# Re-ordered layer transitions, bias masks moved to GpSimd and a re-ordered end in a two-layer masked attention kernel

**Trace summary.** One profiled execution on the slowest core, in us unless ns is written; L12 is line 12 of the kernel. 1 busy time (PEld: TensorE's weight loads), 2 busy tenths in 40 slices (PEclk: granted clock), 3 DMA queues, 4 the chain that ended last, 5 costly groups with the idle time before them and its releaser, 6 DMA issues. The chain is left out here.

```text
span 167.7 us, 4190 instructions; the slowest of 8 cores (164.1 to 167.7 us)
## 1 busy us (share of the span) xinstructions
PE 147.4 (88%) x1660; PEld 84.8 (51%) x1660; DVE 128.6 (77%) x247; ACT 118.7 (71%) x209; POOL 51.4 (31%) x64
## 2 busy tenths in 40 slices
PE   7857899999999747993878989999999999999890
PEld 2431232233356326572332776767767677676660
DVE  1359697999999948667154899977989798979743
ACT  3266898899987947666132877888969986998522
POOL 7600035664553894995700000010002100210020
PEclk9999999999999995699555799999999999999997
DMA  4999980999300000000001000020000100010002
GB/s 138 235 148 127 255 149 0 150 140 157 62 4 0 4 0 4 0 2 8 8 7 44 2 0 4 0 63 4 2 4 0 35 0 4 2 35 0 0 4 62
DMA packets 8323, 7.80 MB, mean 47 GB/s; under 512 B 2416, under 2 KB 6512, under 8 KB 8304
## 3 DMA queue, kind: packets, MB, share of 16 engines
q0 software_dynamic: 4976, 3.93, 18.4%
q1 hardware_dynamic: 3328, 3.61, 7.7%
HBM read 10.42 MB, written 0.52 MB: 65 GB/s over the span
## 5 line engine op out<-in xcount | busy, mean ns | idle before, releaser
L722 DVE SCALAR_TENSOR_TENSOR stage<-psum,clip_mask 128x1024 f32<-128x1024 f32 x32 | 37.8, 1216 | 4.0 <-issue 2.0
L972 ACT ACTIVATE ring<-stage 128x1024 f32<-128x1024 f32 x32 | 33.7, 1053 | 10.1 <-DVE stage L722 10.1
L1010 ACT ACTIVATE stage<-stage,row_max 128x1024 f32<-128x1024 f32 x32 | 36.5, 1149 | 3.6 <-DVE row_max L803 3.0
L813 DVE CUSTOM_DVE_ANT_0 stage<-psum,bias_mask 128x1024 f32<-128x1024 f32 x28 | 33.2, 1221 | 5.4 <-issue 4.4
L527 PEld LDWEIGHTS psum<-ident,stage 128*128 128x128 f32 x256 | 28.2, 143 | 12.4 <-ACT stage L1010 9.1
L527 PE MATMUL psum<-ident,stage 128*128 128x128 f32 x256 | 32.9, 282 | 0.0
L1020 ACT ACTIVATE ring<-psum 128x512 f32<-128x512 f32 x34 | 18.4, 596 | 10.8 <-PE psum L527 10.8
L433 PE MATMUL psum<-q,k 32*128 32x128 f32 (+2 forms) x256 | 19.3, 420 | 4.9 <-DVE stage L722 4.6
L1129 POOL TENSOR_TENSOR context_sum<-context_sum,scaled 128x512 f32<-128x512 f32 x11 | 14.1, 1283 | 29.3 <-DVE scaled L731 29.1
L1166 POOL TENSOR_TENSOR spread_inv<-inv_sum,ones 128x256 f32<-128x256 f32 (+1 forms) x5 | 2.6, 527 | 65.0 <-DVE inv_sum L832 65.0
L825 DVE COPY ring<-psum 128x512 f32<-128x512 f32 x30 | 19.6, 685 | 1.7 <-PE psum L527 1.7
(11 more groups left out here) (104 smaller groups left out, 164.6 us busy)
## 6 DMA issues: line engine op xcount, KB each, us to landing
bias_mask<-adj POOLq DMA_DIRECT2D x1, 2048.0 KB, 16.9
clip_mask<-adj_t POOLq DMA_DIRECT2D x5, 256.0 KB, 12.9
c_in<-pack_c SPq DMA_DIRECT2D x1, 640.0 KB, 8.1
adj_int<-adj_t SPq DMA_DIRECT2D x1, 512.0 KB, 5.9
clip_mask<-adj_t POOLq DMA_DIRECT2D x1, 512.0 KB, 14.0
x_tok<-x SPq DMA_DIRECT2D x1, 512.0 KB, 11.4
b_in<-pack_b SPq DMA_DIRECT2D x1, 448.0 KB, 8.0
a_in<-pack_a SPq DMA_DIRECT2D x1, 386.5 KB, 3.0
```

Of the source, the lines that this page charges most:

```text
L722: dve.scalar_tensor_tensor(out=stage[:, u % STAGE, :].rearrange("p (h n) -> p h n", h=2), in0=pair_banks(u), scalar=0.5, in1=mask_of(s)[:, ...
L813: dve.tensor_tensor_reduce(out=stage[:, u % STAGE, :], in0=psum[:, 2 * (u % 2):2 * (u % 2) + 2, :].rearrange("p b n -> p (b n)"), in1=bias ...
L972: act.activation(ring[:, u % (2 * RING), :], stage[:, u % STAGE, :], ACT.Exp, scale=EXP_SCALE0).then_inc(l0_exped, 1)
L1010: act.activation(stage[:, u % STAGE, :], stage[:, u % STAGE, :], ACT.Exp, bias=row_max[:, u:u + 1], scale=-1.0, accum_out=row_sum[:, u:u + ...
```

**Starting point.**

| | us |
|---|---|
| median of 3 runs (168.55 to 171.72) | 168.97 |
| the profiled execution, its own time | 169.53 |
| its span on the slowest core (core 5) | 167.7 |
| spans of the other seven cores | 164.1 to 165.7 |
| TensorE busy on core 5 | 147.4 (88%) |
| VectorE busy | 128.6 (77%) |
| ScalarE busy | 118.7 (71%) |
| GpSimd busy | 51.4 (31%) |

**Task.**

```python
# layer 0
scores = clip(q @ k.T / sqrt(32), -10, 10);  scores = where(mask == 0, -10.0, scores)
out = softmax(scores) @ v;  out = out @ Wo.T + bo + x
out = (out - mu) * rsqrt(var + 1e-5) * gamma + beta
x = layernorm(x + out)
# layer 1
scores = where(adj == 0, -inf, q @ k.T / sqrt(32));  attn = nan_to_num(softmax(scores))
x = layernorm(x + (attn @ v @ wo.T + bo))
```

**Modification.**

- In layer 0, the projection K0.1 goes into TensorE's step 0, and VectorE takes it out instead of ScalarE. `deviation(1)` stands one instruction group earlier.
- GpSimd's `affine` and `normalise0` work on whole parts with `tensor_tensor` and broadcast operands in place of one `tensor_scalar` for each tile, and the mean is subtracted ahead of the wait for the deviation. `affine` has four passes and still ends with the addition of `x_beta`. One `fold` is left out; TensorE does two products in its place.
- Between the layers TensorE does the last `mix0` and O0.2 ahead of T1.0, `half_scores` and Q1.1 ahead of T1.1, and V1.0 ahead of `other_half_scores`; ScalarE and VectorE take their work in a matching order, with new PSUM banks for Q1.1, T1.1 and V1.0.
- GpSimd makes the bias masks of tiles 2 to 7, behind layer 0's last work on it and ahead of `spread_inverse(0)`. `HELPED` loses pairs 4 and 6.
- At the end, `mix1(6, 1)` and the inverse of group 3 stand ahead of the last two turns; the last group's residual is added by TensorE in PSUM (an identity product with `x_bo`), and its statistics and normalisation read PSUM.

```diff
@@ -59 +59 @@
-    [("K0.first", 6, "act"), ("Q0.0", 7, "dve"), ("K0.rest", 4, "act"), ("V0.0", 6, "act"), ("K0.1", 7, "act"),
+    [("K0.first", 6, "act"), ("Q0.0", 7, "dve"), ("K0.rest", 4, "act"), ("V0.0", 6, "act"), ("K0.1", 7, "dve"),
@@ -61,4 +61,4 @@
-    + [("O0.0", 6, "dve"), ("O0.1", 4, "dve"), ("T1.0", 6, "act"), ("O0.2", 0, "dve"), ("O0.3", 3, "dve"), ("K1.0", 1, "act"),
-       ("Q1.0", 2, "act")]
-    + [("T1.1", 6, "act"), ("T1.2", 7, "act"), ("K1.1", 4, "act"), ("Q1.1", 6, "act"), ("T1.3", 7, "act"), ("K1.2", 5, "act"),
-       ("V1.0", 7, "dve"), ("V1.1", 7, "dve")]
+    + [("O0.0", 6, "dve"), ("O0.1", 4, "dve"), ("O0.2", 0, "dve"), ("T1.0", 6, "act"), ("O0.3", 3, "dve"), ("K1.0", 1, "act"),
+       ("Q1.0", 2, "act"), ("Q1.1", 6, "act")]
+    + [("T1.1", 5, "act"), ("T1.2", 7, "act"), ("K1.1", 4, "act"), ("T1.3", 7, "act"), ("K1.2", 5, "act"),
+       ("V1.0", 0, "dve"), ("V1.1", 7, "dve")]
@@ -89 +89 @@
-HELPED = (4, 6, 8, 12)
+HELPED = (8, 12)
@@ -110 +110 @@
-            if p == 2 * end + 1:
+            if p == 2 * end + 1 and g < 3:
@@ -113,0 +114 @@
+    slots.append(("R3", "act"))
@@ -116 +117 @@
-    return slots + [("R4", "act"), ("O3", "dve"), ("O4", "dve")]
+    return slots + [("O3", "dve"), ("R4", "act"), ("O4", "dve")]
@@ -287 +288 @@
-        NORM_ORDER = [0, 1, 2, 4, 6, 3, 5, 7] + [2 * PARTS + g for g in range(len(GROUPS))]
+        NORM_ORDER = [0, 1, 2, 4, 5, 3, 6, 7] + [2 * PARTS + g for g in range(len(GROUPS))]
@@ -363,0 +365,2 @@
+                    pe.wait_ge(half_masked, 1)
+                if name == "V1.1":
@@ -379 +382 @@
-                    pe.wait_ge(x1_made[part], t - t0 + 1)
+                    pe.wait_ge(x1_made[part], 1)
@@ -407,2 +410,3 @@
-                    pe.wait_ge(l0_folded, 5)
-                    pe.matmul(target, scaled[:, (STEPS - 2) % SCALED, 0:P], w_t["O0"], start=False, stop=False)
+                    pe.wait_ge(l0_folded, 4)
+                    for k in range(2):
+                        pe.matmul(target, scaled[:, (STEPS - 2) % SCALED, k * P:(k + 1) * P], w_t["O0"], start=False, stop=False)
@@ -499,0 +504 @@
+                    taken_from("V1.0")
@@ -568 +572,0 @@
-                pe.wait_ge(l1_normed, g + 1)
@@ -569,0 +574,6 @@
+                last = GROUPS[g][1] == T
+                if last:
+                    pe.wait_ge(x1_biased, 2)
+                    pe.matmul(slot_bank(name)[:, 0:P], ident[:, :], x_bo[:, T - 1, :], start=True, stop=False)
+                pe.wait_ge(l1_normed, g + 1)
@@ -572 +582 @@
-                                   start=True, stop=True)
+                                   start=not last, stop=True)
@@ -593 +602,0 @@
-                if s == 1:
@@ -618,3 +626,0 @@
-            pe.wait_ge(l0_logged, STEPS - 1)
-            fill("T1.0")
-            turn_x1(0)
@@ -623,0 +630,3 @@
+            pe.wait_ge(l0_logged, STEPS - 1)
+            fill("T1.0")
+            turn_x1(0)
@@ -631,0 +641,4 @@
+            half_scores()
+            fill("Q1.1")
+            project1("Q1.1")
+            pe.wait_ge(l0_scaled, STEPS - 1)
@@ -637 +649,0 @@
-            half_scores()
@@ -642,2 +653,0 @@
-            fill("Q1.1")
-            project1("Q1.1")
@@ -648,0 +659,2 @@
+            fill("V1.0")
+            project1("V1.0")
@@ -652,2 +663,0 @@
-            fill("V1.0")
-            project1("V1.0")
@@ -670,0 +681,2 @@
+            mix1(T - 2, 1)
+            turn_inverse(3)
@@ -673 +685 @@
-            mix1(T - 2, 1)
+            project_out1(3)
@@ -676 +687,0 @@
-            project_out1(3)
@@ -687,0 +699,5 @@
+            def take_keys0(name, k_tiles):
+                dve.wait_ge(filled, filled_by(name))
+                dve.tensor_scalar(k0[:, k_tiles[0] * P:k_tiles[1] * P], bank_of(name)[:, 0:(k_tiles[1] - k_tiles[0]) * P],
+                                  b_col["K0"], None, ALU.add).then_inc(taken["dve"], 1)
@@ -778 +794 @@
-                    dve.wait_ge(pool_affined[part], 3)
+                    dve.wait_ge(pool_affined[part], 4)
@@ -853,2 +869,6 @@
-                dve.wait_ge(copied["dve"], copied_by(f"O{g}"))
-                take_stats(2 * PARTS + g)
+                if GROUPS[g][1] == T:
+                    dve.wait_ge(l1_turned, turned_by(f"O{g}"))
+                    take_stats(2 * PARTS + g, slot_bank(f"O{g}")[:, 0:P])
+                else:
+                    dve.wait_ge(copied["dve"], copied_by(f"O{g}"))
+                    take_stats(2 * PARTS + g)
@@ -858 +878 @@
-                n, (t0, t1) = 2 * PARTS + g, GROUPS[g]
+                n, t = 2 * PARTS + g, GROUPS[g][0]
@@ -861,4 +881,3 @@
-                for t in range(t0, t1):
-                    last = dve.tensor_scalar(y[:, t, :], y[:, t, :], moments[:, n, t - t0, 0:1], rstd[:, n, t - t0:t - t0 + 1],
-                                             ALU.subtract, ALU.mult)
-                last.then_inc(out_made[g], 1)
+                source = slot_bank(f"O{g}")[:, 0:P] if GROUPS[g][1] == T else y[:, t, :]
+                dve.tensor_scalar(y[:, t, :], source, moments[:, n, 0, 0:1], rstd[:, n, 0:1],
+                                  ALU.subtract, ALU.mult).then_inc(out_made[g], 1)
@@ -884,0 +904,2 @@
+                if s == 1:
+                    take_keys0("K0.1", (4, 8))
@@ -898 +918,0 @@
-            last_stats(3)
@@ -900,2 +919,0 @@
-            off_mean(3)
-            second_stats(1)
@@ -902,0 +921,4 @@
+            second_stats(1)
+            last_stats(3)
+            off_mean(3)
+            normalise0(2)
@@ -905 +926,0 @@
-            normalise0(2)
@@ -908,0 +930 @@
+            take_values1("V1.0")
@@ -914 +935,0 @@
-            take_values1("V1.0")
@@ -921 +941,0 @@
-            make_bias_masks(2, 4)
@@ -933,2 +952,0 @@
-                if p in (4, 6):
-                    make_bias_masks(p, p + 2)
@@ -941 +958,0 @@
-            copy_turned(UNITS - 2, 0)
@@ -943,2 +959,0 @@
-            copy_turned(UNITS - 1, 0)
-            norm_context(3)
@@ -945,0 +961,3 @@
+            norm_context(3)
+            copy_turned(UNITS - 2, 0)
+            copy_turned(UNITS - 1, 0)
@@ -947 +964,0 @@
-            norm_context(4)
@@ -949,2 +966 @@
-            add_residual1(4)
-            group_stats(4)
+            norm_context(4)
@@ -951,0 +968 @@
+            group_stats(4)
@@ -1043,2 +1060,2 @@
-                if s == 12:
-                    deviation(0)
+                if s in (12, 14):
+                    deviation(s // 2 - 6)
@@ -1050,4 +1066,0 @@
-                if s == 1:
-                    take_keys0("K0.1", (4, 8))
-                if s == 14:
-                    deviation(1)
@@ -1061 +1073,0 @@
-            take_turned_x1(0)
@@ -1062,0 +1075,3 @@
+            take_turned_x1(0)
+            deviation(5)
+            deviation(3)
@@ -1066,2 +1080,0 @@
-            deviation(3)
-            deviation(5)
@@ -1068,0 +1082 @@
+            take_queries1("Q1.1")
@@ -1072 +1085,0 @@
-            take_queries1("Q1.1")
@@ -1093,0 +1107,2 @@
+            take_inverse(3)
+            deviation(2 * PARTS + 2)
@@ -1097 +1111,0 @@
-            deviation(2 * PARTS + 2)
@@ -1135,0 +1150 @@
+                at, done = y[:, t0:t1, :], pool_affined[part]
@@ -1136,0 +1152,3 @@
+                pool.tensor_tensor(at, at, spread_tokens(moments[:, n, 0:t1 - t0, 0], t1 - t0), ALU.subtract).then_inc(done, 1)
+                pool.wait_ge(done, 1)
+                pool.tensor_tensor(at, at, spread(row_of(GAMMA), t1 - t0), ALU.mult).then_inc(done, 1)
@@ -1138,8 +1156,4 @@
-                for t in range(t0, t1):
-                    last = pool.tensor_scalar(y[:, t, :], y[:, t, :], moments[:, n, t - t0, 0:1], rstd[:, n, t - t0:t - t0 + 1],
-                                              ALU.subtract, ALU.mult)
-                last.then_inc(pool_affined[part], 1)
-                pool.wait_ge(pool_affined[part], 1)
-                pool.tensor_tensor(y[:, t0:t1, :], y[:, t0:t1, :], spread(row_of(GAMMA), t1 - t0), ALU.mult).then_inc(pool_affined[part], 1)
-                pool.wait_ge(pool_affined[part], 2)
-                pool.tensor_tensor(y[:, t0:t1, :], y[:, t0:t1, :], x_beta[:, t0:t1, :], ALU.add).then_inc(pool_affined[part], 1)
+                pool.wait_ge(done, 2)
+                pool.tensor_tensor(at, at, spread_tokens(rstd[:, n, 0:t1 - t0], t1 - t0), ALU.mult).then_inc(done, 1)
+                pool.wait_ge(done, 3)
+                pool.tensor_tensor(at, at, x_beta[:, t0:t1, :], ALU.add).then_inc(done, 1)
@@ -1151,3 +1167,3 @@
-                for t in range(t0, t1):
-                    pool.tensor_scalar(x_tok[:, t, :], y[:, t, :], moments[:, n, t - t0, 0:1], rstd[:, n, t - t0:t - t0 + 1],
-                                       ALU.subtract, ALU.mult).then_inc(x1_made[part], 1)
+                pool.wait_ge(done, 5)
+                pool.tensor_tensor(x_tok[:, t0:t1, :], at, spread_tokens(rstd[:, n, 0:t1 - t0], t1 - t0), ALU.mult)\
+                    .then_inc(x1_made[part], 1)
@@ -1158,0 +1175,5 @@
+            def make_bias_masks(t0, t1):
```

(26 more changed lines are left out.)

12 lines of the change are left out of this document (6 added, 6 removed).

**Outcome.** Faster: a run takes 5.4% less time than it did.

The changed kernel takes **159.73 us**, median of 4 runs (158.35 to 160.25), beside 168.76 (168.19 to 171.72) for the kernel before on the same chip: ratio 0.9463, 95% interval 0.9384 to 0.9542. Seven later runs gave 159.72, ratio 0.9394 (0.9335 to 0.9454). In some executions, whatever the kernel, cores of a die run at a lower clock; comparisons leave those executions out, and of experiment 2, where they were three of four, the profiled one among them, the time is not compared and only the five cores that kept the clock up to the last microseconds are read.

A forecast was written before the change was run, and what follows sets the result against it. TensorE alone was taken to bound from pair 4 on. Core 5's replay gave 167.7 - 0.6 - 7.5 - 1.0 = 158.6; with 1.5 for clock and 1.83 around the span, 161.9, forecast as 161.8, range 158.8 to 166.5.

The forecast's parts named there:

- What bounds the kernel: From pair 4's scores to pair 15's last turn, TensorE alone; only an earlier begin or a shorter end pays.
- The start, -0.6: Start of layer 0: K0.1 projected earlier and copied by VectorE lets sums, scores and clips move up, 0.6 us saved.
- The first normalisation, -2.37: Layer 0's first normalisation: GpSimd's shorter passes finish before VectorE arrives, removing its whole 2.37 us idle time.
- Between the layers, -7.5 in all to pair 4: First normalisation and layer transition together: pair 4 begins at 96.4 instead of 103.89 on core 5, 7.5 us sooner.
- The handovers: Throughout the queue-by-queue replay on core 5's axis: each instruction keeps its duration, plus about 0.1 us for a handover.
- GpSimd's masks, 4.6 us each, cost nothing: Three masks on GpSimd ahead of `spread_inverse(0)`: 4.6 us each, costing nothing while one takes under 8.4 us.
- Masks in the steady pairs, 0: Pairs 4 and 6: VectorE and ScalarE work shifts, all hidden under TensorE's 4.0 us a pair, effect 0.
- The end, -1.0: End of layer 1: a filled TensorE wait and the residual off the path bring the last instruction 1.0 us sooner.
- The slowest core's clock, +1.5: Added to the span because the slowest of eight cores counts and may lose clock in smaller holes, 1.5 us.
- Rival (a): Between the layers TensorE's clock falls again to 1.2 GHz, costing 3.6 us: 164.0, or 165.5; chance 0.17.
- Rival (b): GpSimd's masks cost its `tensor_scalar` price, 13.5 us each; TensorE stands at pair 5's R0: 177; chance 0.14.
- Rival (c): The new transition's queue order waits unexpectedly; pair 4's begin moves only 3 to 4 us: 166 to 167; chance 0.07.

The follow-up runs named there:

- experiment 2: The changed kernel with K0.1 projected in step 1 and taken out by ScalarE, as before: 161.68 us, a time not compared.
- experiment 3: The changed kernel with GpSimd's old one-tile passes in both normalisations and the second deviation in its old place: 163.19 us, ratio 0.9703.
- Experiment 5: The changed kernel with the old order between the layers on TensorE, ScalarE and VectorE, GpSimd's new passes and masks kept: 159.55 us, ratio 0.943.
- experiment 6: The changed kernel with both GpSimd's old passes (and the second deviation) and the old order between the layers put back: 166.06 us, ratio 0.9776.
- experiment 1: The changed kernel with all bias masks back on VectorE and ScalarE helping in pairs 4 and 6 again: 158.94 us, ratio 0.9473.
- experiment 7: The changed kernel with a fourth GpSimd operation of a mask's size, on dead data, behind the three masks: 165.03 us, ratio 0.9764.
- experiment 4: The changed kernel with the old order of the end and the last group's residual as an addition on VectorE: 161.92 us, ratio 0.9618.

**Why the prediction was right, and where it was not.**

161.8 us stood against 159.73. The time lies in the predicted range, near its lower end; two errors of opposite sign, 4.1 us for the replay at full clock and 2.4 us for what the slowest core adds, made the difference small. That they offset each other is luck.

**What bounds the kernel**: held. In the changed kernel pair 4's begin still differs between cores, by what the clock took and by when layer 0 starts, and from it to the end all eight need 59.83 to 59.86 us.

**The start, -0.6**: the sign was right, the term mis-sized: 1.5 (experiment 2). Two steps failed. "Two clips later sums and mix on TensorE leave only 0.6 of these 0.9" takes 0.3 away: clip 4 and clip 6 come 1.6 us closer, and only 0.1 of it is given back up to the statistics. And clip 4 was put 0.5 us later for VectorE's copy, where the runs show 0 to 0.4.

**The first normalisation, -2.37**: the mechanism held, the size was 2.0 (experiment 3). Deviation, four passes and VectorE's arrival came in the order predicted. "The further 1.0 us is matmuls that need no longer run at clock 0.50" held in kind: in experiment 3 the stretch to the end of `scale(15)` takes 12.1 to 12.6 us on the six cores whose clock fell in it and 11.46 on the two that kept it, against 11.45 in the changed kernel; on core 5 it went from 13.27 to 11.45.

**Between the layers, -7.5 in all to pair 4**: from clip 6 to pair 4 core 5 went from 83.6 to 74.6 us, 9.0, and core 1, which had lost less clock before, from 80.7 to 74.6. The direction held, the size was short by the handovers below, and one step gave a wrong reason. "`half_scores` no longer waits for `normalise0(1)`, but for Q1.0's copy" is what the trace shows (1.83 us idle <-ACT q), but at full clock the gain is not the reordering's. Experiment 5 waits for `normalise0(1)` as before and reaches pair 4 at the same time: GpSimd's short passes gave the time (1.8 of their 3.8 us lie between `scale(15)` and `half_scores`). With the slow passes the new order gave no more than 0.2 (experiments 3 and 6): Q1.0's copy stands behind `deviation(3)`, which waits for GpSimd too, and what `half_scores` starts sooner (0.7 to 0.9 us) is lost between it and pair 4. I had priced the two edits together, without asking what each is worth while the other stands. "VectorE loses two pieces of 0.69": 12.89 before and 11.70 after, 1.2 of the 1.4; the mask's part is the 0.6 of experiment 1.

**The handovers**: the largest error of size. The replay on core 5's axis gave 158.6, and core 5 took 154.5. I added 0.1 us for each handover to full durations, but neighbours on an engine overlap in the profile: above, the exponential at 17.49 takes 1.05 and its successor starts 0.95 later; two clips take 2.36, where one takes 1.22. Every stretch of the replay but one is 0.3 to 0.9 us shorter in the trace, for that and for the mis-sized terms (the one to `second_stats(0)` is 0.2 longer), 2.8 together. The rest but for rounding, 1.1, is where clip 4 starts, 14.79 and not 15.9, and most of that is luck: the mask load ahead of clip 2 let VectorE start 1.3 us sooner than before. Core 5 before and after:

```profile
12.50 0.43 DVE L707 TENSOR_SCALAR clip_mask<-clip_mask 128x1024 bf16<-128x1024 bf16 x1 [1.79 <-DMA clip_mask<-adj_t]
```

```profile
11.17 0.43 DVE L723 TENSOR_SCALAR clip_mask<-clip_mask 128x1024 bf16<-128x1024 bf16 x1 [0.57 <-DMA clip_mask<-adj_t]
```

**GpSimd's masks, 4.6 us each, cost nothing**: the cost held, the price not. 7.09 is inside the bounds of 0.69 and 13.5, and the choice of the nearest row in kind missed by half. The deadline of 8.4 us was close to the 7.7 that experiment 7 gives: with the price wrong by 2.5 us the step survived on 0.65 of margin each. An estimate by the Trainium skill (GPSIMD Engine Reference, Engine selection: one-input operations roughly at line rate) was 2 us; the trace's 7.09 does not agree with it, and the measurement decides.

**Masks in the steady pairs, 0**: held (experiment 1, 59.86 against 59.85).

**The end, -1.0**: 1.9 measured (experiment 4). The residual's 0.3 and the statistics are as predicted; the mis-sized term is `norm_context(4)`, 0.73 sooner in the prediction. It stands 58.98 us behind pair 4 in experiment 4 and 57.38 in the changed kernel, 1.6 sooner. I counted the filled wait of 0.88 less one of 0.3, but with `mix1(6, 1)` (1.0 us) group 3's output product (0.4) also leaves the stretch between the last transposes and the end of the last mix.

**The slowest core's clock, +1.5**: too small. Core 6 lies 3.9 us above core 5, by two places: 2.3 at the start, where the stretch from its clip 2 to its clip 4 is 5.4 us (core 7: 5.1, the other six 2.9 to 3.9), and 1.6 behind `half_scores`. Of the 2.3 the clock has some 1.4: core 2, at full clock, starts clip 2 within 0.1 us of core 6 and needs 3.94 to clip 4. The other 0.9 is what cores at full clock differ by at clip 4. I had looked for the clock between the layers only; the start of layer 0 stands in no step of mine.

**Rival (a), the clock falls again between the layers**: it did, on cores 0 and 6, but 9.02 and 8.96 against 7.37 us are 1.6, not 3.6. The argument against it, that no hole is longer than 1.6 us, was off too: the one ahead of `half_scores` is 1.83. I had priced every product up to `other_half_scores` at the lower level. Core 6 shows 0.66 in 75 to 80 and 1.00 in 80 to 85, where the other half's scores lie. **Rival (b)** has its mechanism and its place (experiment 7), and was 0.65 us a mask away. **Rival (c)** did not happen: pair 4's begin moved by more than forecast.

What the runs divide, at full clock: K0.1 1.5, GpSimd's passes 3.8, the order 0.0 to 0.2, the masks 0.6, the end 1.9, together 7.8 to 8.0. Between clip 4 and the end lie 147.3 us on core 1 before and 137.7 on core 5 after, 9.6. The remaining 1.6 to 1.8 fits the clock of the kernel before (0.67 on its core 1 from 80 to 85, where `half_scores` to the first mask takes 6.95 against 5.63 in the same order at full clock), but no run holds that kernel at full clock throughout, so this part is argued and not shown.
